# A fused gated cross-attention and FP4 feed-forward block: full tiles in place of narrow ones, joined value products, fewer buffers, another order

### What is the reference?

```python
def fp4_quant_dequant(x):                       # blocks of 16 along the last dim
    xb = x.reshape(shape[:-1] + (shape[-1] // BLOCK, BLOCK))
    scale = jnp.maximum(jnp.max(jnp.abs(xb), axis=-1, keepdims=True) / 6.0, 1e-12)
    idx = jnp.searchsorted(_MID, jnp.abs(xb / scale))
    return (_GRID[idx] * jnp.sign(xb / scale) * scale).reshape(shape)

def xattn(query, ctx):                          # 16 heads of 16
    Q, K, V = query @ W_q.T + b_q, ctx @ W_k.T + b_k, ctx @ W_v.T + b_v   # split in heads
    weights = softmax(einsum('bhqd,bhkd->bhqk', Q, K) / sqrt(16))
    return heads_joined(einsum('bhqk,bhkd->bhqd', weights, V)) @ W_o.T + b_o

def ffn(x):
    h = silu(fp4_linear(x, w_gate)) * fp4_linear(x, w_up)
    return fp4_linear(h, w_down)                # fp4_linear quantises both operands

x = x + tanh(g_xattn[0]) * xattn(layernorm(x), ctx_1024)
x = x + tanh(g_ffn[0]) * ffn(layernorm(x))
```

### Which lines change?

- **Down product.** The sixth tile is filled up to 128 rows: rows 64 to 127 of the high part of the hidden activations repeat the high part (one more copy by ScalarE per group), rows 64 to 127 of the high part of the weights hold the low part, and rows 64 to 127 of the low part of the activations are zero. So two matmuls do the work of three, and they now come first.
- **Maxima.** The array of split maxima is padded with zeros from 3 x 16 to 8 x 16 columns, and the transpose writes 128 partitions in place of 48.
- **Values.** One call multiplies four quads of heads in place of two; PR_BUFS goes from 3 to 5.
- **Layer norm 1** writes over its input; **the context** has one buffer in place of two; W_o is loaded elsewhere in the setup.
- **Order.** All engines' loops and RING have a new order, and several steps are put one iteration earlier or later.

```diff
-PR_BUFS = 3
+PR_BUFS = 5
...
-        c_in = sb("c_in", [P, 2, BATCHES, D])
+        c_in = sb("c_in", [P, BATCHES, D])
...
-        xn = sb("xn", [P, BATCHES, D])
...
-        mparts = sb("mparts", [P, BATCHES, MAX_ROWS, HEADS], BF16)
+        mparts = sb("mparts", [P, BATCHES, P // HEADS, HEADS], BF16)
...
-        OT0, HT1, KP, OT1, XQT, VP, AT, HT2, GU0, GU1, OP, GU2, GU3, GU4, CT, DN, XNT, GU5, HT0, QP = range(20)
+        GU4, GU5, QP, DN, OT0, HT0, HT1, KP, OT1, XQT, VP, HT2, AT, GU0, GU1, OP, GU2, CT, XNT, GU3 = range(20)
...
+                    lo = wdT[1][:, k:k + n, :] if rows_ == P else wdT[0][LAST:P, k:k + n, :]
...
             def load_x(g):
-                wait_from(sp, xn_ready, 2 * (g - 1))
+                wait_from(sp, xnT_ps, g - 1)
...
             def load_c(g):
-                wait_from(sp, cT_ps, g - 1)
-                sp.dma_start(c_in[:, g % 2], c_g[g]).then_inc(ctx_loaded[g % 2], 16)
+                wait_from(sp, cT_ps, g)
+                sp.dma_start(c_in[:], c_g[g]).then_inc(ctx_loaded, 16)
...
+            nc.scalar.activation(hqT[1][LAST:P, KF - 1, :], ident[LAST:P, 0:1].broadcast_to([LAST, TOK]), ACT.Identity, scale=0.0)\
+                .then_inc(w_zero, 1)
...
                     nc.scalar.activation(hqT[0][0:rows_, k:k + n, :], hidden_psum(c, k, n)[0:rows_], ACT.Identity).then_inc(hqT_hi, 1)
+                if c == 2:
+                    nc.scalar.activation(hqT[0][LAST:P, KF - 1, :], hidden_psum(c, KF - 1, 1)[0:LAST, 0], ACT.Identity).then_inc(hqT_hi, 1)
...
-                wait_from(act, pv_ps, (n - PR_BUFS) // 2 + 1)
+                wait_from(act, pv_ps, (n - PR_BUFS) // 4 + 1)
...
-                    normalise(xn, x_in[:, g % 2], ln1_scale, rstd, shift, g, xnT_ps, xn_ready)
...
+                    normalise(x_in[:, g % 2], x_in[:, g % 2], ln1_scale, rstd, shift, g, xnT_ps, xn_ready)
...
-                lhs = [[t[0:(P if k < KF - 1 else LAST), k, b * SEQ:(b + 1) * SEQ] for k in range(KF)] for t in hqT]
-                rhs = [[t[0:(P if k < KF - 1 else LAST), k, :] for k in range(KF)] for t in wdT]
-                product(bank(DN)[:, b * D:(b + 1) * D], lhs, rhs).then_inc(down_ps, 1)
+                dst = bank(DN)[:, b * D:(b + 1) * D]
+                for part in range(2):
+                    pe.matmul(dst, hqT[part][:, KF - 1, b * SEQ:(b + 1) * SEQ], wdT[0][:, KF - 1, :], start=(part == 0), stop=False)
+                lhs = [[t[:, k, b * SEQ:(b + 1) * SEQ] for k in range(KF - 1)] for t in hqT]
+                rhs = [[t[:, k, :] for k in range(KF - 1)] for t in wdT]
+                product(dst, lhs, rhs, False).then_inc(down_ps, 1)
...
-                pe.transpose(pv_bank[0:MAX_ROWS * HEADS, 0:SEQ // 2].bitcast(BF16), mparts[:, b].rearrange("p t h -> p (t h)"),
+                pe.transpose(pv_bank[:, 0:SEQ // 2].bitcast(BF16), mparts[:, b].rearrange("p t h -> p (t h)"),
...
-            def values(g, pair):
-                b = pair // 2
-                pe.wait_ge(p_ready, 8 * g + 2 * pair + 2)
-                if pair == 0:
+            def values(g, b):
+                pe.wait_ge(p_ready, 8 * g + 4 * b + 4)
+                if b == 0:
...
-                for q in (2 * pair, 2 * pair + 1):
-                    q4 = q % 4
+                for q4 in range(4):
                     for i in range(4):
```

More of the change, by code:

```diff
@@ L142, in flamingo_block @@
         w_lo = sem("w_lo")
+        w_zero = sem("w_zero")
         setup_fill = sem("setup_fill")
@@ L147, in flamingo_block @@
         x_loaded = [sem(f"x_loaded{i}") for i in range(2)]
-        ctx_loaded = [sem(f"ctx_loaded{i}") for i in range(2)]
+        ctx_loaded = sem("ctx_loaded")
         ln1 = sem("ln1")
@@ L220, in group @@
             return g if 0 <= g < GROUPS else None
-        RING = [(5, attn_ready, 2, 1),
+        RING = [(7, gu_act, 8, 6),
+                (7, gu_read, 4, 4),
+                (2, qf_ready, 4, 4),
+                (9, o_ready, 1, 1),
+                (5, attn_ready, 2, 1),
+                (8, hqT_lo, 4, 1),
                 (8, hqT_lo, 4, 2),
@@ L271, in weight_tiles @@
             tiles = []
-            for i, (w, src) in enumerate(((wqT, x_in[:, 0]), (wkT, x_in[:, 1]), (wvT, c_in[:, 0]), (woT, c_in[:, 1]))):
+            for i, (w, src) in enumerate(((wqT, x_in[:, 0]), (wkT, x_in[:, 1]), (wvT, c_in[:]), (woT, wo_in))):
                 b = ring[:, i, :].rearrange("p (k t) -> p k t", k=KD)
-                tiles.append((lambda part, w=w: w[part][:], b, P,
+                tiles.append(([(w[0][:], b)], [(w[1][:], w[0][:], b)],
                               [(b[:, k, t * P:(t + 1) * P], src[:, t, k * P:(k + 1) * P]) for k in range(KD) for t in range(KD)],
@@ L280, in weight_tiles @@
                     b = ring[:, len(tiles) % 4, :]
-                    tiles.append((lambda part, k=k, col=col, w=w: wguT[part][:, k, col:col + w], b[:, 0:w], P,
+                    hi, lo = (wguT[part][:, k, col:col + w] for part in range(2))
+                    tiles.append(([(hi, b[:, 0:w])], [(lo, hi, b[:, 0:w])],
                                   [(b[:, t * P:(t + 1) * P], gu[:, col // P + t, k * P:(k + 1) * P]) for t in range(w // P)],
@@ L306, in _ @@
                 sp.dma_start(x_in[:, i], rows(w)).then_inc(w_loaded, 16)
-            for i, w in enumerate((w_v, w_o)):
-                sp.dma_start(c_in[:, i], rows(w)).then_inc(w_loaded, 16)
+            sp.dma_start(c_in[:], rows(w_v)).then_inc(w_loaded, 16)
+            sp.dma_start(wo_in, rows(w_o)).then_inc(w_loaded, 16)
             gu = gu_in.rearrange("p (t d) -> p t d", d=D)
@@ L378, in _ @@
             for it in range(ITERS):
+                if (g := group(it, 2)) is not None:
+                    send_k(g, 0)
+                if (g := group(it, 2)) is not None:
+                    send_q(g, 1)
+                if (g := group(it, 0)) is not None:
+                    load_x(g)
+                if (g := group(it, 2)) is not None:
+                    send_k(g, 1)
                 if (g := group(it, 9)) is not None:
@@ L398, in _ @@
                     load_ops(g)
+                if (g := group(it, 1)) is not None:
+                    send_q(g, 0)
                 if (g := group(it, 0)) is not None:
@@ L473, in _ @@
             for it in range(ITERS):
+                if (g := group(it, 6)) is not None:
+                    scale_and_shift(g, ln2, ln2_scale, mv2, var_e2, neg2, rstd2, shift2, xn2_ready)
+                if (g := group(it, 4)) is not None:
+                    split_max(g, 0)
+                if (g := group(it, 7)) is not None:
+                    product_C(g, 0)
+                if (g := group(it, 6)) is not None:
+                    block_scale(qx, xq_steps, g)
                 if (g := group(it, 7)) is not None:
@@ L477, in _ @@
                     product_C(g, 1)
-                if (g := group(it, 4)) is not None:
-                    split_max(g, 1)
+                if (g := group(it, 1)) is not None:
+                    scale_and_shift(g, ln1, ln1_scale, mv, var_e, neg, rstd, shift, xn_ready)
                 if (g := group(it, 7)) is not None:
@@ L485, in _ @@
                     split_1(kf, kparts, k_split, g, kf_ready)
+                if (g := group(it, 4)) is not None:
+                    split_max(g, 1)
+                if (g := group(it, 5)) is not None:
+                    add_bias(g)
+                if (g := group(it, 6)) is not None:
+                    product_A(g, 0)
                 if (g := group(it, 2)) is not None:
                     split_2(qf, qparts, q_split, g)
-                if (g := group(it, 5)) is not None:
-                    add_bias(g)
                 if (g := group(it, 2)) is not None:
                     split_2(kf, kparts, k_split, g)
[L492 to L503, removed]
         @block.scalar
@@ L647, in _ @@
                 if (g := group(it, 4)) is not None:
+                    exponential(g, 3)
+                if (g := group(it, 1)) is not None:
+                    high(xnT[0][:], XNT, xnT_ps, g + 1, q_ps, g, xnT_hi)
+                if (g := group(it, 4)) is not None:
                     exponential(g, 4)
                 if (g := group(it, 6)) is not None:
-                    up_A(g, 1)
+                    gate_A(g, 1)
+                if (g := group(it, 5)) is not None:
+                    normalise(xn2, x1[:, g % X1_BUFS], ln2_scale, rstd2, shift2, g, xqT_ps, xn2_ready)
                 if (g := group(it, 4)) is not None:
@@ L654, in _ @@
                     exponential(g, 5)
+                if (g := group(it, 6)) is not None:
+                    up_A(g, 1)
+                if (g := group(it, 6)) is not None:
+                    gate_up_C(g, 1)
+                if (g := group(it, 4)) is not None:
+                    exponential(g, 6)
                 if (g := group(it, 3)) is not None:
                     take_mT(g, 0)
+                if (g := group(it, 4)) is not None:
+                    exponential(g, 7)
```

(122 more changed lines are left out.)

179 lines of the change are left out of this document (49 added, 130 removed).

### Where does the old version spend its time?

How to read it: one execution, slowest core, us unless ns; L and a number is a source line. 1 busy time by engine, 2 the same in 40 slices (tenths; PEclk the granted TensorE clock), 3 DMA queues, 4 the chain that set the end, 5 groups by cost and what they waited for, 6 DMA issues and landing times. The chain is left out here.

```text
span 2038.2 us, 50187 instructions
## 1 busy us (share of the span) xinstructions
PE 1930.9 (95%) x18360; PEld 1682.5 (83%) x18360; DVE 1817.0 (89%) x3118; ACT 1240.5 (61%) x2772; POOL 1273.5 (62%) x1740
## 2 busy tenths in 40 slices
PE   1579999999999999999999999999999999999996
PEld 1457888888888888888888888888888888888875
DVE  6248999999999999999999999999999999999986
ACT  1356666666666666666666666666666666666541
POOL 2236766766676667667666766676676667666541
PEclk9689999999999999999999999999999999999997
DMA  2566556655655565566556545655564565456300
GB/s 86 111 132 124 112 111 121 123 115 111 127 119 111 118 126 118 111 121 123 113 113 123 123 110 117 127 115 113 121 123 115 112 126 121 108 118 117 64 22 21
DMA packets 206468, 226.31 MB, mean 111 GB/s; under 512 B 27280, under 2 KB 193680, under 8 KB 193936
## 3 DMA queue, kind: packets, MB, share of 16 engines
q1 hardware_dynamic: 199696, 221.53, 52.3%
q10 hardware_dynamic: 6528, 1.57, 0.4%
HBM read 154.34 MB, written 67.11 MB: 109 GB/s over the span
## 5 line engine op out<-in xcount | busy, mean ns | idle before, releaser
L874 PE MATMUL ring<-wguT,xqT 128*128 128x512 f32 (+1 forms) x2304 | 553.1, 384 | 2.3 <-DVE xqT L694 2.3
L874 PEld LDWEIGHTS ring<-wguT,xqT 128*128 128x128 f32 x2304 | 410.4, 189 | 65.5 <-DVE xqT L694 3.1
L874 PE MATMUL ring<-wdT,hqT 128*128 128x256 f32 (+1 forms) x2304 | 331.6, 293 | 6.8 <-DVE hqT L694 6.8
L584 ACT ACTIVATE pr<-st_bank 128x512 f32<-128x512 f32 x512 | 309.8, 605 | 36.2 <-PE st_bank L937 33.6
L750 DVE TENSOR_REDUCE mneg<-s_bank 128x8 f32<-128x1024 f32 x256 | 306.6, 1198 | 27.2 <-PE s_bank L967 27.0
L874 PEld LDWEIGHTS ring<-wdT,hqT 128*128 128x128 f32 (+1 forms) x2304 | 291.9, 190 | 25.4 <-DVE hqT L694 7.3
L462 POOL TENSOR_TENSOR h<-u,yh 128x192 f32<-128x192 f32 x128 | 85.7, 669 | 226.2 <-DVE u L734 226.0
L937 PE MATMUL st_bank<-qs,ks 99*128 99x128 bf16 x2048 | 202.3, 221 | 15.6 <-DMA qs<-mT 7.7
L458 POOL TENSOR_TENSOR h<-u,yh 128x512 f32<-128x512 f32 x128 | 193.4, 1511 | 27.2 <-DVE u L729 18.2
L937 PEld LDWEIGHTS st_bank<-qs,ks 99*128 99x128 bf16 x2048 | 142.3, 98 | 53.7 <-issue 23.4
L466 POOL TENSOR_SCALAR qx_s<-qx_amax 128x32 f32<-128x32 f32 x64 | 101.8, 1591 | 123.8 <-DVE qx_amax L671 123.8
(11 more groups left out here) (126 smaller groups left out, 4519.4 us busy)
## 6 DMA issues: line engine op xcount, KB each, us to landing
ks<-k_scr SPq DMA_DIRECT2D x384, 128.0 KB, 7.3
q_scr<-qparts SPq DMA_DIRECT2D x384, 64.0 KB
k_scr<-kparts SPq DMA_DIRECT2D x384, 64.0 KB
qs<-q_scr SPq DMA_DIRECT2D x64, 384.0 KB, 4.8
x_in<-in_x_dram SPq DMA_DIRECT2D x64, 256.0 KB, 2.9
c_in<-in_ctx_dram SPq DMA_DIRECT2D x64, 256.0 KB, 8.6
qs<-q_scr SPq DMA_DIRECT2D x64, 256.0 KB, 5.5
x<-in_x_dram SPq DMA_DIRECT2D x64, 256.0 KB, 2.7
```

The costliest lines, as they stand in the source:

```text
L584: nc.scalar.activation(pr[:, n % PR_BUFS], st_bank[:].rearrange("p (h t) -> p h t", h=4), ACT.Exp).then_inc(p_ready, 1)
L874: ins = pe.matmul(dst, lhs[a][k], rhs[b][k], start=(k == 0 and i == 0), stop=(k == n - 1 and i == 2))
```

### How fast was the old version?

| | before |
|---|---|
| median of 3 runs | 2038.68 us (2038.46 to 2040.78) |
| profiled execution: its own time | 2040.05 us |
| profiled execution: span | 2038.2 us |
| TensorE (PE) busy | 1930.9 us, 95% |
| VectorE (DVE) busy | 1817.0 us, 89% |
| GpSimd (POOL) busy | 1273.5 us, 62% |
| ScalarE (ACT) busy | 1240.5 us, 61% |
| granted TensorE clock, mean | 0.981 |
| DMA, mean | 111 GB/s |

### What happened to the run time?

New time over old: 1.1235, so slower.

| | before | after |
|---|---|---|
| median | 2038.57 us (2038.14 to 2040.78) | 2290.07 us (2289.43 to 2293.99) |
| ratio | | 1.1235, 95% interval 1.1216 to 1.1255 |
| span of the profiled execution | 2038.2 us | 2288.4 us |
| TensorE busy | 1930.9 us | 1956.2 us |
| VectorE busy | 1817.0 us | 1905.1 us |

The change made the kernel 251.5 us slower, where 58 us less had been forecast.

The account below looks back on a forecast made before the run. TensorE was taken to bound the kernel, at 29.5 us per group. Savings of 47, 6 and 9 us, together 62, with perhaps 5 given back by waits, led to 1981 us, range 1948 to 2025.

Parts of the forecast that it names:

- waits opened by the tighter order may give back 5 us: Across the reordered engine loops, new waits were allowed to return 5 us of the 62 us saved.
- The way to the other side: New order makes TensorE wait on VectorE or ScalarE, say 1.5 us every group; about 2070 us; chance 0.10 slower.
- VectorE needs 27.7 us per group: VectorE's work per group of two sequences, read from the old profile, leaving 0.8 us slack under the new period.
- what the filled tile is worth: Down product's last tile: 0.37 us less per block, twice per group, 64 times, 47 us, assuming the narrow form costs.
- The period of 28.5 us: Forecast time per group after the change, 1.0 us below the old 29.5, still above VectorE's 27.7.
- The two small terms: TensorE savings beside the down product: 6 us from full transposed maxima and 9 us from joined values.
- joining the blocks of values: Two 16-matmul value blocks joined save one switch into the 32-column form, 0.07 us, two times per group: 9 us.
- full transposes of the maxima: Transposed maxima, 238 ns each, become full: 0.05 us saved on each, 128 times, 6 us.
- The layer norm in place and the single context buffer: Both buffer changes were said to move no work.

### Why was the prediction wrong?

**The main cause of the slowdown is the place of two calls in the DMA queue's loop.** One queue issues the transfers in the order of its calls. The change puts the store of a result and the load of the residual input behind the second send of the key parts. That send waits for ScalarE late in each group, the load waits for the store because both use one buffer, and GpSimd's bias add, VectorE's residual add and a product of TensorE wait for the load. With only these two calls moved back to the head of the loop, the changed kernel took 2047.6 us in place of 2290.1: 242.5 of the 251.5 us lost. The opposite move, the two calls put late in the kernel before and nothing else, took it from 2038.9 to 2462.5 us (a single run). It costs in every group because, as the trace reads, it is a loop, and it runs through VectorE and not through TensorE. From one residual add (1001.05 us) VectorE works almost without a pause to the result (done at 1017.9). That result frees the bank for the product of the keys (1018.07); ScalarE takes them from it (1019.76) and has their parts done at 1027.1; then come the send, the store, the load (1030.66), the bias add and the next residual add (1034.80). VectorE stands still 4.1 us per group in that wait (61.4 us in 15), and with its 29.2 us of work that is 33.3 of the 33.9 us of a group. TensorE stood 2.8 us in its wait behind it (41.3 us in 15). After three stops in four it then ran some microseconds at 1.2 GHz, and one stretch of matmuls took 5.9 us in place of 4.3; but the groups in which the clock stayed at 2.4 GHz were as long (33.88 us against 33.90), so the clock is no part of the price that the trace shows.

**The step that failed first: "waits opened by the tighter order may give back 5 us".** That term, 0.08 us per group, stood without a reason: no order of any loop was followed for it. What the runs showed in its place is 242.5 us, 3.8 per group. The prediction read TensorE's rows and the sums of the engines; the queue of DMA issues has no busy time and stood in neither. The order of its calls stood in the full diff (it is not among the lines shown here), and the semaphores and the shared buffer in the kernel. The way to the other side was named: TensorE waits on VectorE or ScalarE 1.5 us in every group, 2070 us, with a chance of 0.10. TensorE did wait on VectorE, but the cause behind it, the queue, was not named, and the price was too small: VectorE's wait is 4.1 us per group, and a group took 33.9 us, 5.4 more than the 28.5 forecast.

**The second step that failed: "VectorE needs 27.7 us per group", so 28.5 us is free for TensorE.** VectorE's need was taken over from the old order. In the new one it is 29.2 to 29.3 us, with as many instructions, and that bounds the kernel once the two calls are moved back: with the narrow tile put back there as well, which gives TensorE more to do, the time rose by only 4 us (2051.5). It comes with the new order and not with the filled tile: with the tile alone filled, in the order of before, VectorE needs 27.6 us. Most of the added time lies in a few steps of the quantiser, and of these the scaling of xn, the step behind it and a bf16 addition became short again when GpSimd's work beside them was cut. With two of GpSimd's products cut to a few columns, the scaling of xn fell from 1382 to 679 ns and the kernel from 2047.6 to 1989.5 us; with one of its subtractions cut as well, to 1960.1 us. Each time the kernel won about what VectorE's work lost (62.4 and 27.2 us). What these two runs take away is GpSimd's work, so GpSimd was also earlier with other things. That could give little: with the two calls moved back VectorE waited for GpSimd only 0.2 us per group. The gains agree with the shorter steps. The Trainium skill, "SBUF — State Buffer", section "Who interferes with whom", says that a VectorE instruction with two SBUF inputs contends with a GpSimd instruction that reads SBUF, and calls this contention an exclusive lock. The trace of the scaling agrees: it has two SBUF inputs, and the 0.68 us that it takes alone became 1.40 when it started 0.44 us into a product of 1.28 us; it ended 0.56 us after that product. GpSimd's next product, begun as the first one ended, took 1.05 us, against 0.60 elsewhere.

**What was right: what the filled tile is worth.** The forecast for filling the half-empty sixth tile of the down product was 47 us, from 0.208 us for a narrow matmul (64 rows) and 0.125 for a full one. Done alone in the kernel before, where TensorE is always busy, it gave 50.8 us, and a block took 2.11 us where 2.13 was forecast. Only 0.125 of the 0.39 us saved per block is the matmul that is left out; the rest belongs to the 64-row form, or in part to the new place of the filled tile at the head of the block, which no run tests apart. The period of 28.5 us was met in one run: with the two calls moved back and GpSimd's products and subtraction cut, a group took 28.5 us, and TensorE was busy 99% of it. The Trainium skill, "TensorEngine Tiling (Array Packing)", section "Key Properties", says that changing the tiling mode drains TensorE; whether that is what the 64-row form pays for, no run here shows.

**The two small terms were right in sign.** They were 9 us for joining the blocks of values and 6 us for full transposes of the maxima. In the run with the two calls moved back, one joined block of values, 32 matmuls, went from 1021.42 to 1022.43 us, 1.01 us, against two blocks of 0.58: 0.15 us less, where 0.07 was said. The full transposes of the maxima have a mean of 226 ns in place of 238, where 50 ns less was put; what they give to the time was not tested. None of it can be seen in the result, since TensorE is not what bounds there. The layer norm in place and the single context buffer show no wait in the 500 us looked at; they were not undone alone.

In all: of the 309 us between forecast and result (1981 and 2290.1), 242.5 are the queue. For the 67 us left VectorE's longer steps are the cause that the runs show, but not an exact sum: with GpSimd's products and one subtraction cut, the kernel won back 87 us, more than was missing, and these runs leave GpSimd's work out as well.

### What carries over to other kernels?

When a diff reorders the loops of several engines, walk the in-order DMA queue first: for each load, what stands ahead of it, what that waits for, and whether its buffer is freed by a store of the same iteration. It has no busy time, so no table of engines shows it. And take VectorE's time per group as a property of the order, not of the instructions: when the engine next in line has only a few per cent of slack, look at what will run beside its steps with two SBUF inputs before a saving on the first engine is counted.

### What did the runs show of the hardware?

- A matmul with 64 rows in the contraction, among full ones, cost more than a full one: 0.208 against 0.136 us of busy time, and filling three of them into two full ones, put at the head of the block, saved 0.39 us per block where the matmul left out is 0.125.
- TensorE's granted clock fell from 1.00 to 0.50 after a stop of 2.9 us, stood at 0.92 in the window from 4.2 to 6.1 us after the stop and at 1.00 behind it. The length of the stop alone did not decide it: of 24 stops of 2.4 to 3.5 us, one in each group, 18 were followed by such a fall, and 6 of 2.5 to 2.7 us were not. The mean clock was 0.96 in the steady part, and the groups with the fall were no longer than those without, since TensorE was not what bounded.
- GpSimd's steps grew beside VectorE too: its bias add of 128x512 took 2568 ns on average in the kernel before, and 1277 ns after the change, when VectorE stood waiting for it. In the run with the two calls moved back, a cast of 128x16 took 1.56 us, ending with a VectorE step of 1.62 us that had begun 0.11 us before it; the same cast took 0.20 us in the kernel before.
- VectorE's one-input step from xn to qx_v (uint16) had a mean of 464 ns in the kernel before, 662 with the new order and the two calls moved back, where it ran beside a product of GpSimd, and 398 with that product cut.
